# Values matmuls in four pieces, GpSimd casts in the gate and last stages, and a rotation that waits for the decay mask

**Trace summary.** How to read it: one execution, slowest core, us unless ns; L and a number is a source line. 1 busy time by engine, 2 the same in 40 slices (tenths; PEclk the granted TensorE clock), 3 DMA queues, 4 the chain that set the end, 5 groups by cost and what they waited for, 6 DMA issues and landing times.

```text
span 324.7 us, 10705 instructions
## 1 busy us (share of the span) xinstructions
PE 290.8 (90%) x4642; PEld 207.6 (64%) x4650; DVE 246.5 (76%) x478; ACT 173.6 (53%) x279; POOL 120.0 (37%) x118
## 2 busy tenths in 40 slices
PE   5886799899999999999999999998988989819882
PEld 5675479589689779779779779885733443303320
DVE  7999959758779759639659638666359999985994
ACT  2781146355456452552552552446289999539940
POOL 6894920871950860870680420020004214200000
PEclk9999599999999999999999999999599999967999
DMA  6944003404303402402501201201062232000345
GB/s 203 295 132 131 2 2 101 166 2 134 130 3 118 147 2 89 176 4 72 191 4 47 87 4 41 94 2 68 0 189 71 73 121 65 0 3 0 146 177 195
DMA packets 18749, 28.30 MB, mean 87 GB/s; under 512 B 1744, under 2 KB 8976, under 8 KB 18704
## 3 DMA queue, kind: packets, MB, share of 16 engines
q1 hardware_dynamic: 18704, 27.64, 25.5%
HBM read 19.21 MB, written 8.42 MB: 85 GB/s over the span
## 4 chain that ended last, share of the span: by engine, by line
PE 69%; DVE 18%; issue 6%; ACT 4%; POOLq 1%; DVEq 0%; ACTq 0%; POOL 0%
PE psum L702 14%; PE psum L743 8%; PE psum L1025 6%; PE psum L768 5%; PE psum L727 5%; PE psum L853 4%; PE psum L857 4%; PE psum L1048 3%; PE psum L868 3%; PE psum L807 3%; DVE arena L1400 3%; PE psum L854 2%; PE psum L855 2%; PE psum L860 2%; PE psum L859 2%
## 5 line engine op out<-in xcount | busy, mean ns | idle before, releaser
L1190 DVE TENSOR_TENSOR arena<-psum,xq_mem 128x512 f32<-128x512 f32 x64 | 39.7, 682 | 7.6 <-PE psum L727 7.6
L418 POOL TENSOR_TENSOR xT_lo<-arena,xT 128x512 fp32r<-128x512 f32 x14 | 17.5, 1273 | 68.6 <-ACT xT L537 68.6
L1025 PE MATMUL psum<-xq_mem,guT 128*128 128x512 bf16 (+1 forms) x156 | 35.9, 379 | 3.9 <-ACT xq_mem L646 2.6
L467 POOL TENSOR_TENSOR arena<-xin,silu 128x1024 f32 (+2 forms) x7 | 13.3, 1893 | 56.3 <-ACT xin L663 56.3
L1204 DVE TENSOR_TENSOR yT_lo<-psum,yT 128x256 fp32r<-128x256 f32 x32 | 12.0, 416 | 27.2 <-ACT yT L531 27.2
L743 PE MATMUL psum<-arena 64*32 64x64 f32 x2048 | 29.6, 226 | 3.4 <-DVE arena L1190 2.6
L1025 PEld LDWEIGHTS psum<-xq_mem,guT 128*128 128x128 bf16 x160 | 15.0, 98 | 24.7 <-issue 4.1
L743 PEld LDWEIGHTS psum<-arena 64*32 64x32 f32 x2048 | 19.7, 108 | 16.5 <-issue 15.7
L1048 PE MATMUL psum<-arena,dT 128*128 128x512 bf16 x94 | 25.1, 411 | 5.2 <-DVE arena L1400 5.0
L658 ACT ACTIVATE silu<-psum,gu_x 128x1024 f32<-128x1024 f32 (+1 forms) x24 | 25.0, 1042 | 5.4 <-PE psum L1025 2.9
L526 ACT ACTIVATE arena<-psum,pmask 128x512 f32<-128x512 f32 x32 | 20.2, 683 | 14.0 <-PE psum L860 12.8
(11 more groups left out here) (223 smaller groups left out, 730.3 us busy)
## 6 DMA issues: line engine op xcount, KB each, us to landing
arena<-in_x SPq DMA_DIRECT2D x9, 512.0 KB, 4.0
x_dram<-arena SPq DMA_DIRECT2D x8, 512.0 KB, 4.0
pooled<-x_dram SPq DMA_DIRECT2D x8, 512.0 KB, 3.7
xin<-in_x_t SPq DMA_DIRECT2D x7, 512.0 KB, 4.8
out<-pooled SPq DMA_DIRECT2D x7, 512.0 KB, 2.8
cs_rows<-cs_dram SPq DMA_DIRECT2D x12, 256.0 KB, 5.1
pooled<-in_w_qkv_t SPq DMA_DIRECT2D x3, 256.0 KB, 4.8
pooled<-in_w_down SPq DMA_DIRECT2D x1, 704.0 KB, 8.2
```

What stands on the lines that cost most here:

```text
L1025: mm = pe.matmul(o[:, 512 * half:512 * half + 512], gT[i][:, c, v * P:v * P + P], xq[:, c, bass.ds(TB * n + 512 * half, 512)], start=(c == ...
L1190: dve.tensor_tensor(dec[:, c, r, :, :], bank[S_BANK[r]].rearrange("q (n k) -> q n k", n=PP), two_heads, ALU.mult).then_inc(dec_done, 1)
```

**Old kernel.**

| what | value |
|---|---|
| median of three runs | 326.75 us (322.53 to 327.02) |
| profiled execution, its own time / its span | 326.45 us / 324.7 us |
| busy: PE, DVE, ACT, POOL | 290.8, 246.5, 173.6, 120.0 us |
| granted TensorE clock, 30 to 40 us / 40 to 200 us | 0.69 / 0.98 to 1.00 |
| granted clock, 280 to 290 / 290 to 300 us | 0.82 / 0.67 |
| busy from 240 to 260 us, of 20: PE, DVE, ACT, POOL | 18.75, 18.18, 19.42, 5.98 us |
| busy from 290 to 310 us, of 20: PE, DVE, ACT, POOL | 17.28, 15.91, 19.44, 0.00 us |
| maximum handed to ScalarE's first squeeze | at 289.40 us |
| last matmul in the chain of waits ends | at 318.09 us |

**Reference program.**

```python
x = x + attn(rotate(x))                     # rotate: (x0, x1) pairs turned by angle f * dt, scaled by a ** dt
# attn: q, k, v = x @ W_qkv.T, 16 heads of 16; k layer-normed in each head
#       S = gamma * S + v k^T ; y = S q     # decayed linear attention, gamma = sigmoid(log_gamma)
#       y @ W_o.T
x = x + ffn(pool(x))                        # pool: tanh scores, masked softmax over the 64 tokens, weighted mean
# ffn: xq = int8 rounding of pooled x with ONE scale, the maximum of the whole tensor
#      h  = silu(xq @ Wg.T) * (xq @ Wu.T)   # 704 hidden
#      hq = int8 rounding of h with ONE scale, the maximum of the whole tensor
#      hq @ Wd.T
```

**Modification.**

- Start: VectorE applies the mask to the decay matrix before the first Newton steps instead of after them; GpSimd's rotation of group 1 waits for that product; ScalarE loads the Exp table earlier; nine extra matmuls stand after the first group's scores.
- Attention groups: the eight values blocks that alternated with half projections become four pairs that alternate with whole projections.
- Gate stage: loops unrolled, three silu buffers instead of two, two up buffers instead of one, GpSimd multiplies steps (1,3,5), (1,3), (1,3,5), (1,3) instead of (3,5) three times and (3), and does the six casts of the later pooled rows that ScalarE did.
- Last stage: GpSimd does the casts of steps 1, 2, 4 (eleven of 24), VectorE the squeeze of step 0 of each tile; 17 extra matmuls stand around the maximum; the last tile is multiplied half by half.

```diff
 def rotate(g):
   if g == 1:
     pool.wait_ge(csr_ok, 2)
+    pool.wait_ge(dec_ok, 1)
...
-            with pool.Fori(0, NB - 1) as n:
-                multiply(n, False)
+            def widen_rows(i, k):
+                pool.wait_ge(q8_ok, i)
+                pool.tensor_copy(xq[:, :, 512 * i:512 * i + 512], q8[:, k, :].rearrange(...)).then_inc(xq_ok, 1)
+            for n in range(NB):
+                for v in range(V):
+                    if v == 0 and n == 0:
+                        widen_rows(2, 0)
+                    if v == 0 and n < NB - 1:
+                        widen_rows(2 * n + 3, 1)
+                    if v == LAST and n < NB - 2:
+                        widen_rows(2 * n + 4, 0)
+                    if is_lent(n, v):
+                        pool.wait_ge(up_ok, lent(n, v))
+                        pool.tensor_tensor(hid_step(n, v), up_tile(n, v), silu_tile(n, v), ALU.mult).then_inc(hl_ok, 1)
+            for n in range(NB):
+                for v in range(V):
+                    if pool_widens(n, v):        # v in (1, 2, 4), not (0, 1)
+                        pool.wait_ge(h8_act, squeezed_by_act(n, v))
+                        pool.tensor_copy(hid_q[...], h8[:, 2 * v:2 * v + m, :]).then_inc(hq_pool, 1)
...
 (TensorE, in group g)
                 scores(g, 1)
+                if g == 0:
+                    keep_clock(9, bank[3][:, 0:P], ident, ident[:, :])
...
-                    values(g, 0, 0, 0)
-                    project_half(g + 1, K_BANK, 1, 0, 0, k_mm)
-                    values(g, 0, 0, 1)
-                    project_half(g + 1, K_BANK, 1, 0, 1, k_mm)
+                    values_pair(0, 0)
+                    project_whole(K_BANK, 1, 0, k_mm)
...
-                    project_half(g + 1, Q_BANK, 0, 0, 0, q_mm)
                     squares(g + 1, 0, 0)
-                    values(g, 1, 0, 1)
-                    project_half(g + 1, Q_BANK, 0, 0, 1, q_mm)
+                    project_whole(Q_BANK, 0, 0, q_mm)
...
+            keep_clock(12, bank[7], identb, gT[0][:, 0, 0:512])
             every_row(h_sc[:, 0:1], hm_ok, hm_all)
+            keep_clock(5, bank[7], identb, gT[0][:, 0, 0:512])
...
 (VectorE)
+            dve.tensor_tensor(decay, decay, base[:, 1, :]..., ALU.mult).then_inc(dec_ok, 1)
             newton(0)
             for g in range(G):
                 if g == 0:
-                    dve.tensor_tensor(decay, decay, base[:, 1, :]..., ALU.mult).then_inc(dec_ok, 1)
...
             for n in range(1, NB):
-                for v in range(V):
-                    widen(n, v)
-                    if v < 4:
-                        finish(n - 1, v)
+                squeeze(n, 0)
+                widen(n, 0)
+                finish(n - 1, 0)
+                finish(n - 1, 1)
+                widen(n, 3)
+                finish(n - 1, 2)
+                finish(n - 1, 3)
+                widen(n, 5)
```

More of the change, by code:

```diff
@@ L37 @@
 V = LAST + 1
-LENT, LENT_LAST = (3, 5), (3,)
-DVE_FIRST = (1, 4)
+LENT = ((1, 3, 5), (1, 3), (1, 3, 5), (1, 3))
+POOL_WIDENS = (1, 2, 4)
 QMAX = 127.0
@@ L271, in up_bank, with is_lent, own, lent @@
             return psum[:, 2048 * (v % 2) + 1024:2048 * (v % 2) + 1024 + span(v)]
[L274 to L285, removed]
-            else:
-                engine.wait_ge(h_ok, own(n, v, last))
-        def before(n, v, last):
-            return (n, v - 2, last) if v >= 2 else (n - 1, v + V - 2, False)
+        def is_lent(n, v):
+            return v in LENT[n]
+        def own(n, v):
+            return sum(not is_lent(m, w) for m in range(n + 1) for w in range(V if m < n else v)) + 1
+        def lent(n, v):
+            return sum(is_lent(m, w) for m in range(n + 1) for w in range(V if m < n else v)) + 1
+        def made(engine, n, v):
+            if is_lent(n, v):
+                engine.wait_ge(hl_ok, lent(n, v))
+            else:
+                engine.wait_ge(h_ok, own(n, v))
+        def before(n, v, steps):
+            return divmod(V * n + v - steps, V)
+        def silu_tile(n, v):
+            return silus[(V * n + v) % len(silus)][:, 0:span(v)]
+        def up_tile(n, v):
+            return ups[(lent(n, v) - 1) % len(ups)][:, 0:span(v)]
+        def pool_widens(n, v):
+            return v in POOL_WIDENS and (n > 0 or v > 1)
+        def dve_squeezes(n, v):
+            return v == (0 if n else 1)
+        def squeezed_by_act(n, v):
+            return sum(not dve_squeezes(m, w) for m in range(n + 1) for w in range(V if m < n else v + 1))
+        def squeezed_by_dve(n):
+            return 2 + n
+        def widened_by_pool(n, v):
+            return sum(pool_widens(m, w) for m in range(n + 1) for w in range(V if m < n else v + 1))
+        def widened_by_dve(n, v):
+            return 1 + sum(not pool_widens(m, w) for m in range(n + 1) for w in range(V if m < n else v + 1))
+        def wait_widened(engine, n, v):
+            if pool_widens(n, v):
+                engine.wait_ge(hq_pool, widened_by_pool(n, v))
+            else:
+                engine.wait_ge(hq_dve, widened_by_dve(n, v))
         @block.sync
@@ L567, in _ @@
             for k in range(DC):
-                act.wait_ge(xT_tr, k + 1)
-                act.activation(xT[:, k, :], bank[6 + k][:, :], ACT.Copy).then_inc(xT_ok, 1)
+                if k:
+                    act.wait_ge(xT_tr, k + 1)
                 if k == 0:
@@ L572, in _ @@
                     act.activation(lg[:, 3, :], lg[:, 2, :], ACT.Ln).then_inc(lg_ln, 1)
+                    act.wait_ge(xT_tr, 1)
+                act.activation(xT[:, k, :], bank[6 + k][:, :], ACT.Copy).then_inc(xT_ok, 1)
+                if k == 0:
+                    act.activation(table[:, :], f_col, ACT.Exp)
             act.wait_ge(csr_tr, 1)
@@ L649, in _ @@
             act.wait_ge(xs_ok, 1)
             round_rows(1, 1)
-            widen_rows(1, 1)
-            def gates(n, first, last):
+            act.wait_ge(q8_ok, 1)
+            act.activation(xq[:, :, 512:1024], q8[:, 1, :].rearrange("p (c t) -> p c t", c=DC), ACT.Copy).then_inc(xq_ok, 1)
+            round_rows(2, 0)
+            for n in range(NB):
                 for v in range(V):
                     act.wait_ge(g_mm, V * n + v + 1)
[L656 to L659, removed]
+                    if V * n + v >= len(silus):
+                        made(act, *before(n, v, len(silus)))
+                    act.activation(silu_tile(n, v), gate_bank(v), ACT.Silu, scale=gu_x[:, 0, v:v + 1]).then_inc(silu_ok, 1)
+                    if is_lent(n, v):
@@ L660, in gates @@
                         act.wait_ge(u_mm, V * n + v + 1)
[L661 to L679, removed]
+                        if lent(n, v) > len(ups):
+                            act.wait_ge(hl_ok, lent(n, v) - len(ups))
+                        act.activation(up_tile(n, v), up_bank(v), ACT.Copy).then_inc(up_ok, 1)
+                    if v == 0 and n < NB - 1:
+                        round_rows(2 * n + 3, 1)
+                    if v == 3 and n < NB - 2:
+                        round_rows(2 * n + 4, 0)
@@ L682, in _ @@
             act.wait_ge(hs_ok, 1)
+            act.activation(h8[:, 1, :], hid[:, 1, :], ACT.Identity, scale=k_col[:, 0:1]).then_inc(h8_act, 1)
             for n in range(NB):
                 for v in range(V):
-                    if n == 0 and v in DVE_FIRST:
+                    if dve_squeezes(n, v) or n == 0 and v == 0:
                         continue
                     if n:
-                        act.wait_ge(hq_ok, V * (n - 1) + v + 1)
+                        wait_widened(act, n - 1, v)
@@ L931, in _, with values_pair, project_whole @@
                 if g + 1 < G:
-                    values(g, 0, 0, 0)
+                    def values_pair(half, i):
+                        values(g, half, i, 0)
+                        values(g, half, i, 1)
+                    def project_whole(o, s, j, signal):
+                        project_half(g + 1, o, s, j, 0, signal)
+                        project_half(g + 1, o, s, j, 1, signal)
+                    values_pair(0, 0)
                     pe.wait_ge(xT_ok, DC * (g + 1) + DC)
@@ L999, in _, with products @@
             keep_clock(6, bank[7], identb, gT[0][:, 0, 0:512])
-            def products(n, first, last):
+            def products(n):
                 for v in range(V):
@@ L1005, in products @@
                         o = gate_bank(v) if i == 0 else up_bank(v)
-                        if first and v == 0 and i == 0:
+                        if n == 0 and v == 0 and i == 0:
                             pe.wait_ge(pl_cp, 2 * G)
@@ L1010, in products @@
                         elif v == 0 and i == 0:
-                            pe.wait_ge(xq_ok, 2 * n + 1)
-                        if not (first and v < 2):
-                            m, w, in_last = before(n, v, last)
+                            pe.wait_ge(xq_ok, 2 * n)
+                        if V * n + v >= 2:
+                            m, w = before(n, v, 2)
```

(94 more changed lines are left out.)

75 lines of the change are left out of this document (35 added, 40 removed).

**Outcome.** Run time went down by 4.5%.

| | before | after |
|---|---|---|
| median | 325.7 us (four runs, with the three above) | 309.63 us (307.31 to 315.11) |
| ratio, 95% interval | 1 | 0.955 (0.949 to 0.961) |
| profiled execution / span | 326.45 / 324.7 us | 307.31 / 305.4 us |

The change makes the kernel faster: the ratio is 0.955, the medians are 16.1 us apart. Of the four executions of the changed kernel one, 315.11 us, ran at a lower mean clock (0.971) than the other three (0.989 to 0.998).

A forecast was written before the change was run, and what follows sets the result against it. The prediction took four stretches, each with its own limit: VectorE's waits at the start, TensorE in the attention groups, ScalarE in the gate and last stages. 3 + 5.6 + 3 + 4.5 = 16 us, from 326.75 to about 311 us, between 305 and 318.

The forecast's parts named there:

- The start, forecast 3 us: Start: holding back GpSimd's rotation of group 1 speeds VectorE's subtractions and larger product, 3 us off; late rotation and higher clock cancel.
- The microsecond that the forecast gave back: Start: the rotation ends late, so the first K projection waits for its low part, about 1 us lost.
- a removed alternation is worth 0.2 us: Attention groups: each avoided switch between values and projections on TensorE saves 0.2 us, four in each of seven groups, 5.6 us.
- The gate stage, forecast 3 us: Gate stage: ScalarE loses six casts and gains three copies, VectorE loses three products, TensorE then sets the pace; 3 us.
- The last stage, forecast 4.5 us: Last stage: ScalarE's squeezes pace it; fewer step-0 squeezes (about 3 us), held clock and half-by-half ending give 4.5 us together.
- The way to no gain: Last stage: GpSimd's eleven casts at 2.36 us take 26 us and pace it; kernel about 322 us; within 2% given 0.09.

**Why the time came out as forecast, and what was mis-sized.**

The main cause is four separate gains, each in its own stretch, with no single one that carries the result, 16.1 us between the medians. With one part undone at a time, the changed kernel's stretches grew by 5.2 us (GpSimd's wait at the start), 2.2 to 2.7 us (values in pairs), 3.1 us (gate-stage casts off ScalarE) and 3.2 us (last-stage casts off VectorE, about two of them the clock), each by single traces: only for the first does the total time show it clear of the spread. The forecast was 311 us and 309.63 were measured. That it came so near is in part luck: the start gave 3.4 us more than its term, the pairs 3 us less than theirs.

**The start, forecast 3 us, measured 6.4** (4.25 to the first values matmul, 2.1 in group 0, the first of the eight groups). Right was the mechanism: GpSimd's rotation of the next group made VectorE wait, a 128x512 subtraction 1.77 us for 0.68. Holding the rotation until the mask product was done brought the first values matmul from 34.52 to 30.27 us, and with the wait alone taken out the slow operations came back and the start was 5.2 us longer. Too small was the size, for three reasons that the trace showed. Operations on a few dozen elements were held too: 1.26 us for 0.17. The mask product left the path behind the Newton steps, 1.22 us, while TensorE waited on VectorE. And group 0 ran at a clock of 1.00 and not 0.69: without nine extra matmuls behind the first scores one trace lost 1.3 us of it, while the median did not move. The microsecond that the forecast gave back, for the first K projection waiting on the late rotation, was 0.3 us. The Trainium skill's page "SBUF — State Buffer", section "Who interferes with whom", says that a VectorE operation with two SBUF inputs, or in a two-port mode, and a GpSimd one that reads SBUF block each other for the whole instruction. It also says that an operation with at most one SBUF input outside those modes does not contend. The trace agrees: a product with one input in PSUM took 0.62 us beside the same rotation.

**The step that failed: "a removed alternation is worth 0.2 us: four in each of seven groups, 5.6 us"**, an alternation being a change from values matmuls to projections and back. Measured: 0.53 us a group, 0.13 us for each removed alternation, and with eight pieces put back 2.7 us in all, 2.2 to 2.3 against traces in which TensorE paused once. On the K side the two that go save 0.37 us, as the forecast had it: from the first values block to the first Q-side one it took 5.13 us, and now 4.76. On the Q side the two save 0.16 us (6.42 to 6.26), since the small sums of squares now stand between values and projection, and the slow first projection matmul stands behind them too. In group 0 the pairs gained nothing: with eight pieces put back the next scores came 0.1 to 0.3 us earlier, and the chain of waits shows the whole projection waiting 0.3 us for the low part of the late rotation.

**The gate stage, forecast 3 us, measured 2.96.** ScalarE had been busy 19.4 of 20 us. With the six casts given back to ScalarE alone, the stage was 3.07 us longer and ScalarE busy 10.00 of 10 us; it then took 49.69 us to the last reduction, against 49.77 in the kernel before, so the added buffers, GpSimd's three further products and the unrolled loops bought nothing while ScalarE kept the casts. Whether the casts would gain as much without them, no run shows.

**The last stage, forecast 4.5 us, measured 4.66, but for another reason than stated.** The forecast had ScalarE's squeezes as the pace, as ScalarE was busy 19.44 of 20 us. But the chain of waits of the kernel before has only the first squeeze in it, then twenty of TensorE's matmuls, which began at the lower level, and then VectorE's casts and TensorE's matmuls on them, the last of which ended 5.0 us after the last squeeze. In the new stage both are full from 280 to 290 us (VectorE 9.93 of 10, ScalarE 10.00), then ScalarE falls to 3.52 while VectorE stays at 9.48, and the chain has no squeeze of ScalarE. With the eleven casts back on VectorE the stage took 33.9 us instead of 30.67, about two of it VectorE's extra work and about two the clock, less a shorter drain; in that trace the chain does start with 13.3 us of ScalarE's squeezes. The seventeen extra matmuls around the maximum are the second part, and a doubtful one: without them the stage took 32.2 us, at a clock of 0.58 from 270 to 280 us. But from the last reduction to the end, which takes in what they delay, it was 33.9 us without them, 32.6 with them in the changed kernel's trace, and 34.3 in the three traces with the same last stage in which the clock had fallen before them. The half-by-half ending and VectorE's squeezes of step 0 were undone in no run.

**The way to no gain did not come.** By it GpSimd's casts would have paced the last stage. It charged such a cast like GpSimd's product, 2.36 us; even so eleven make 26 us, and that stage had taken 28.7 us to its last matmul and 35.3 to the end. The cast took 1.04 us, and 1.26 beside VectorE; VectorE's own went from 0.69 to 0.96 us, so that the eleven moved casts still left it with less.

**What the forecast could not hold.** The two profiles differ by 19.3 us, of which 2.85 lie between the last transposes and the gate stage, where nothing was changed: 5.07 us against 3.39 for the same 32 matmuls, at a clock of 0.50 against 1.00. Six further profiles, of kernels with that code too, had both lengths (3.39 to 3.59 us four times, 5.01 and 5.07 once each), so this is the execution's and not the change's. The medians, 16.1 us apart, carry less of it.

**What to carry to other kernels.**

Before an engine is given work in a quiet place, look at what its neighbour is doing there: the same rotation cost nothing beside products that read PSUM, and 5 us beside operations that work in SBUF alone. Reordering one engine without the wait that belongs to it can be a loss: with the mask product moved forward and the rotation not held, the first values matmul came 1.9 us later than before the change. And matmuls that only hold the clock belong behind, not ahead of, the small matmul that a barrier waits for, or must be few enough to end before it at the lower level as well: the twelve ahead of it held a finished maximum up by 1.7 us in four of six traces. And a busy share does not name the pace: in the last stage before the change ScalarE was busy 19.44 of 20 us, and the chain of waits had one squeeze of it.

**What the runs showed of the hardware.**

- GpSimd casts 128x1024 int8 to bf16 in 1.04 us, less than half of its product with two inputs (2.36 us).
- VectorE's operations of 16 or 24 elements took 1.26 and 1.27 us beside GpSimd's product, and 0.17 and 0.18 us without it. The lengths fit a wait for the other's whole instruction of 1.3 us, not a slower rate.
- TensorE's clock after the same wait of 0.93 us in the same code was 0.50 in one execution and 1.00 in another. After the 2 us of idle time ahead of the hidden maximum, twelve matmuls took 2.76 us in one trace and eleven records 4.05 us in another.
- A 128x128 matmul behind a 64x32 block starts its successor 0.33 to 0.35 us later instead of 0.23 to 0.24, and so does the first behind a block of 8-column matmuls (0.32 us).
